# A four-layer graph network on one core: layer 2's logits two ticks earlier, a ring of 16 rows in layer 1, longer register loads, and two waits at the joints of stages

## The chip, the cores and the metric

The program runs on one core of a Trainium2 chip. The metric is device time in microseconds of one execution, median of three runs. Engines are named PE (TensorE), PEld (its weight load), DVE (VectorE), ACT (ScalarE), POOL (GpSimd) and SP (SyncE, which issues most transfers).

## The reference

Four layers over 6250 nodes of 256 numbers and 100000 edges sorted by target node (`dst`). Layers 1 and 2 are the ones that the change touches.

```python
h = relu(layernorm(x)); x = x + L0(h)     # attention over 4 heads, rows of node pairs
h = relu(layernorm(x)); x = x + L1(h)     # graph convolution:
#   h = h @ W; norm = deg^-0.5[src] * deg^-0.5[dst]; out[dst] += h[src] * norm
h = relu(layernorm(x)); x = x + L2(h)     # edge attention and a feed-forward block:
#   q, k, v = xn @ Wq + bq, ...; ep = edge_features @ We + be
#   scores = sum_c(q[dst] * (k[src] + ep)) * scale * edge_weight    (8 heads)
#   ex = exp(scores - segment_max(scores, dst)[dst])
#   out[dst] += ex * v[src], divided by the segment sum of ex
#   x = x + alpha * (out @ Wo + bo);  x = x + beta * (gelu(ln(x) @ W1 + b1) @ W2 + b2)
h = relu(layernorm(x)); x = x + L3(h)     # graph attention with edge features, 8 heads
```

## The kernel before, in words

The edges are cut into 832 steps of up to 128 edges (`NS`); a step belongs to one tile of 128 target nodes. In each edge stage POOL gathers the source rows of one step with one indirect transfer (L678 in layer 1, L1084 in layers 2 and 3), and PE adds them up per target node with a one-hot matrix (L763, L1302). A ring of PSUM banks takes the sums; ACT moves a bank to `acc` and clears the next (L797/L811, L1353/L1395).

Each engine runs its own list of instructions, written out by hand: `ticks` calls `body(it, u)` once per tick, and a tick starts one step. `U` ticks make one round of the hardware loop. An operation for a step `lag` ticks earlier is written as `quad(it, u, lag)` (one operation for four steps) or, for 16 steps together, as `group(it, u, tick, back)`. So the order on each engine is fixed by these numbers. What lets an operation start is a semaphore.

Layer 2 (`attention_edges` with `scored` true, tag e2) does for each four steps on DVE:

- L1259 adds the edge part to the gathered keys (waits for the gather's semaphore `s_got`),
- L1272, twice, multiplies by the queries that PE spread over the edges (L1323, tile `e_pq`),
- L1277 sums to logits,
- L1246 multiplies the gathered values by the exponentials `ex`. It is the last reader of the gathered rows: its semaphore `s_wgt` lets POOL gather four new steps into the ring `got` of 32 steps.

For each 16 steps (one group; 52 in all) DVE also runs a chain of small operations for the running maximum of every target node (`maxima`: L1106, L1139, L1145, then L1151, L1155, L1160, then L1166, L1172, L1174, L1178, L1183, L1189, L1193, L1198, L1206, L1211, L1217, L1222). In between PE is asked five times: L1332 transposes the logits into `e_pb`, L1335 gives `e_px` for L1166, L1339 for L1183, L1344 for L1217, L1348 for L1222. L1234 scales the running sum in its bank by the factor that results; it waits (`s_mm`) for all earlier L1302 of PE.

PE, ACT and DVE read addresses that depend on the graph from a table `steps` with a register load (`offsets`, L633); `IN_PE` is the number of registers that one load fills on PE.

Two joints between stages matter too. `run_flags` builds the flags of every step and stores them in device memory (`runs`, 8 stores of 426 KB) before the loads and the projection of layer 0. And after layer 2's edge stage the rows `xr`, whose room the edge stage had used, are loaded again (6.3 MB, `ldx`), then the weights of the feed-forward block (`ld3`).

## Time and profile before

| | |
|---|---|
| median of 3 runs | 5357.77 us (5353.85 to 5380.41) |
| the profiled execution's own time | 5348.71 us |
| its span | 5346.9 us |
| busy, share of the span | PE 65%, PEld 47%, DVE 60%, ACT 45%, POOL 56% |
| edge stage of layer 1 | first gather at 570.2, last at 1654.9 us |
| edge stage of layer 2 | first gather at 1908.9, last at 3331.0 us |
| edge stage of layer 3 | first gather at 3986.7, last at 5137.9 us |

The busy shares are means over stages with different limits: the three edge stages hold two thirds of the span, and each has to be read by itself. The profiled execution is 9 us under the median, within the spread of the runs.

### The profile page before, as it was taken

Reading aid. Unit: us, or ns where it says so; the run is one execution under the profiler, and the core shown is the slowest. Engines: PE = TensorE matmul, PEld = TensorE weight load, DVE = VectorE, ACT = ScalarE, POOL = GpSimd, SP = SyncE. Lnnn points to the kernel's source line nnn. Section 1 sums busy time; section 2 is a strip of 40 time slices with the busy share of each in tenths; the row PEclk is TensorE's granted clock in tenths of the full one; section 3 lists DMA queues with packets and bytes.
Section 4 is the critical chain, followed back from the end, with each engine's and each line's share of the span. In section 5 each row is a group of like instructions: output and inputs, shape, how many; then the busy total and the mean of one; then the engine's idle time right before and its main releaser. Section 6 shows DMA issues by size and latency. Waiting matters only on the chain. (4 is left out here: it accounts for less than half of the span.)

```text
span 5346.9 us, 90958 instructions
## 1 busy us (share of the span) xinstructions
PE 3467.7 (65%) x15000; PEld 2495.7 (47%) x15001; DVE 3201.2 (60%) x6949; ACT 2379.8 (45%) x6815; POOL 2970.1 (56%) x2869
## 2 busy tenths in 40 slices
PE   1042677777773877777777777489965777777750
PEld 0032455555552655545544455279953444444430
DVE  6434455555555568888888888352225555556649
ACT  2132445555552325555555555433333444444443
POOL 2144577777773046666666665220017777777736
PEclk9976888989896879899899998799986777777775
DMA  4321566666664266676666666100034444444431
GB/s 130 90 73 55 154 192 189 192 193 193 193 191 124 84 190 205 204 207 206 202 206 203 203 207 188 69 1 0 0 131 127 127 127 127 127 127 127 128 104 48
DMA packets 548133, 754.20 MB, mean 141 GB/s; under 512 B 203410, under 2 KB 421872, under 8 KB 547532
## 3 DMA queue, kind: packets, MB, share of 16 engines
q0 software_dynamic: 154832, 464.50, 30.7%
q1 hardware_dynamic: 393212, 288.80, 17.5%
q14 instruction: 67, 0.55, 0.0%
q8 instruction: 22, 0.36, 0.0%
HBM read 625.45 MB, written 129.11 MB: 141 GB/s over the span
## 5 line engine op out<-in xcount | busy, mean ns | idle before, releaser
L1302 PE MATMUL e_sum<-xr 128*128 128x264 f32 x3328 | 1278.9, 508 | 311.7 <-DVE e_sum L1234 122.4
L1084 POOL DMA_INDIRECT e_got<-t_kv,srct x832 | 912.9, 1097 | 510.8 <-DVE xr L1246 303.9
L1084 POOL DMA_INDIRECT e_got<-t_xp,srct x832 | 899.0, 1080 | 253.6 <-issue 253.6
L1395 ACT ACTIVATE acc<-e_sum x1664 | 647.3, 389 | 814.9 <-PE e_sum L1302 711.8
L678 POOL DMA_INDIRECT l_got<-t,srct x832 | 832.4, 1001 | 253.6 <-issue 151.2
L1302 PEld LDWEIGHTS e_sum<-xr 128*128 128x128 f32 x3328 | 699.3, 237 | 510.7 <-issue 417.1
L763 PE MATMUL l_sum<-l_got,l_sel 128*128 128x256 f32 x1664 | 638.0, 473 | 294.3 <-DMA l_got<-t,srct 245.1
L1323 PE MATMUL e_pq<-acc,xr 128*128 x1664 | 512.8, 438 | 118.6 <-DVE xr L1272 103.7
L811 ACT ACTIVATE acc<-l_sum x832 | 319.5, 384 | 539.0 <-PE l_sum L763 522.2
L763 PEld LDWEIGHTS l_sum<-l_got,l_sel 128*128 128x128 f32 x1664 | 289.2, 216 | 454.9 <-issue 448.0
L1323 PEld LDWEIGHTS e_pq<-acc,xr 128*128 128x128 f32 x1664 | 356.5, 222 | 243.2 <-issue 182.3
L1259 DVE TENSOR_TENSOR xr<-e_got,xr 128x1024 f32<-128x1024 f32 x208 | 252.7, 1215 | 167.9 <-DMA e_got<-t_kv,srct 167.8
L731 DVE CAST l_turned<-l_pr 128x512 bf16<-128x512 f32 x208 | 143.9, 692 | 330.6 <-PE l_pr L781 312.4
L1353 ACT ACTIVATE e_sum<-xr 128x264 f32 (+1 forms) x836 | 328.3, 393 | 15.0 <-POOL xr L1080 14.8
L1353 ACT ACTIVATE e_sum<-e_zeros 128x264 f32 (+1 forms) x836 | 327.1, 392 | 7.1 <-POOL e_zeros L1080 7.0
L797 ACT ACTIVATE l_sum<-l_zeros 128x256 f32 (+1 forms) x836 | 319.5, 382 | 11.4 <-POOL l_zeros L674 11.4
L1272 DVE TENSOR_TENSOR xr<-xr,e_pq 128x512 f32<-128x512 f32 x416 | 276.6, 674 | 13.0 <-PE e_pq L1323 6.7
L598 PE MATMUL p_pj_t<-ident,p_pj_z 128*128 128x128 f32 x392 | 82.3, 295 | 301.3 <-ACT p_pj_z L571 299.7
L1246 DVE TENSOR_TENSOR xr<-e_got,e_ex 128x1056 f32<-128x1056 f32 x208 | 261.4, 1257 | 0.0
L1246 DVE TENSOR_TENSOR xr<-e_got,xr 128x1056 f32<-128x1056 f32 x208 | 258.7, 1244 | 0.0
L1277 DVE TENSOR_REDUCE xr<-xr 128x32 f32<-128x1024 f32 x208 | 250.8, 1206 | 0.2
L1080 POOL MEMSET e_zeros<- 128x264 f32 x1 | 0.3, 318 | 431.6 <-POOLq L1976 431.6
(304 smaller groups left out, 5825.7 us busy)
## 6 DMA issues: line engine op xcount, KB each, us to landing
e_selt<-one_hot_rows SPq DMA_DIRECT2D x416, 128.0 KB, 2.2
l_ef<-in_edge_attr_dram SPq DMA_DIRECT2D x832, 32.0 KB
one_hot_rows<-l_turned SPq DMA_DIRECT2D x208, 128.0 KB
one_hot_columns<-l_selb SPq DMA_DIRECT2D x208, 128.0 KB
e_selb<-one_hot_columns SPq DMA_DIRECT2D x208, 128.0 KB, 3.0
l_got<-t,srct POOLq DMA_INDIRECT x832
layer_edge_part<-l_ep SPq DMA_DIRECT2D x52, 256.0 KB
xr<-layer_edge_part SPq DMA_DIRECT2D x52, 256.0 KB, 2.7
```

Source lines behind the costliest of these rows:

```text
L678: pool.indirect_dma_start(got[:, t % R, :], None, table, bass.IndirectOffsetOnAxis(k.src[:, t:t + 1], 0)).then_inc(s_got[t % R], 16)
L763: nc.tensor.matmul(banks[:, ds(at[0][u % IN_PE], D)], sel[:, u % 8, :], got[:, u % R, :], start=False, stop=True, skip_group_check=True).t ...
L797: clear = lambda at: nc.scalar.activation(banks[:, at], zeros[:, :], ACT.Copy).then_inc(s_clear, 1)
L811: nc.scalar.activation(k.acc[:, ds(slot, D)], banks[:, ds(last, D)], ACT.Copy).then_inc(s_acc, 1)
L1084: pool.indirect_dma_start(got[:, t % U, :], None, table, bass.IndirectOffsetOnAxis(k.src[:, t:t + 1], 0)).then_inc(s_got[t % U // 4], 16)
L1246: nc.vector.tensor_tensor(wgt[:, slot % RING:slot % RING + 4, :].rearrange("p s (h c) -> p s h c", h=H), got[:, slot:slot + 4, first:].rea ...
L1259: nc.vector.tensor_tensor(prod[:, slot % 8:slot % 8 + 4, :].rearrange("p s (h c) -> p s h c", h=H), got[:, slot:slot + 4, 0:D].rearrange(" ...
L1272: nc.vector.tensor_tensor(two, two, pq[:, m * 512:m * 512 + 2 * D], ALU.mult).then_inc(s_mul, 1)
L1302: nc.tensor.matmul(banks[:, ds(own_bank[0][a % IN_PE], AW)], sel[:, a % RING, :], wgt[:, a % RING, :], start=False, stop=True, skip_group_ ...
L1323: last = nc.tensor.matmul(pq[:, 2 * n * D // 2:2 * n * D // 2 + D], one_hot, k.acc[:, ds(tile + AW, D)], start=True, stop=True)
L1353: clear = lambda at: nc.scalar.activation(banks[:, at], zeros[:, :], ACT.Copy).then_inc(s_clear, 1)
L1395: nc.scalar.activation(k.acc[:, ds(slot, AW)], banks[:, ds(last, AW)], ACT.Copy).then_inc(s_acc, 1)
```

## The change

Four edits.

1. Layer 1: the ring of gathered rows has 16 places instead of 8; two gathers share one semaphore (which counts 32 for a pair).
2. Layer 2: `SOON = 2`. The group operations of `maxima`, the exponentials, L1246 (weights) and the copy of the column one-hots on ACT stand two ticks earlier; the first L1272 one tick, the second L1272 one tick, L1277 two ticks. L1259, L1234 and PE's sums L1302 keep their ticks.
3. `IN_PE` is 8 instead of 4: PE loads eight registers at once in all edge stages.
4. The flags' store is waited for only after layer 0's edge stage (the buffer `rf_f` lives until then), and the reload of `xr` goes out together with the weights of the feed-forward block instead of ahead of them.

```diff
-IN_ACT, IN_PE = 4, 4
+IN_ACT, IN_PE = 4, 8
...
-    U, R = 2 * G, 8
+    U, R = 2 * G, 16
...
-                                            ).then_inc(s_got[t % R], 16)
+                                            ).then_inc(s_got[t % R // 2], 16)
...
-                        pe.wait_ge(s_got[u % R], 16 * fills(it, u, U, R) + k.seen[u % R])
+                        pe.wait_ge(s_got[u % R // 2], 32 * fills(it, u, U, R) + k.seen[u % R // 2])
...
-                                 flags[:, :, :]).then_inc(s_st, 16)
-                sp.wait_ge(s_st, 16 * H)
+                                 flags[:, :, :]).then_inc(k.s_runs, 16)
...
-    LATE, RING = (8, 16) if scored else (24, 32)
+    LATE, RING, SOON = (8, 16, 2) if scored else (24, 32, 0)
...
         def group(it, u, tick, back):
 
 
+            u = u + SOON
...
-                    if scored and (q := quad(it, u, U - 8)):
+                    if scored and (q := quad(it, u, U - 10)):
...
-                    if g := group(it, u, LATE % G, 2 + LATE // G):
+                    if g := group(it, u - SOON, LATE % G, 2 + LATE // G):
...
-                    if q := quad(it, u, U + 2):
+                    if q := quad(it, u, U + 2 - SOON):
...
-                        if scored and (q := quad(it, u, 8 + m)):
+                        if scored and (q := quad(it, u, 7 + m)):
...
-                    if scored and (q := quad(it, u, 10)):
+                    if scored and (q := quad(it, u, 8)):
...
-                    if scored and (q := quad(it, u, U + 1)):
+                    if scored and (q := quad(it, u, U - 1)):
...
+        with nc.Block() as block:
+            @block.sync
+            def _(sp):
+                sp.wait_ge(k.s_runs, 16 * H)
...
-        load(nc, "ldx", [(xrv, k.x_dram.ap())])
...
-            load(nc, "ld3", [(wot[:, :, :], rows_of(wo)), (bot[:, :], spread(bo)), (wf1t[:, :, :], rows_of(wf1)),
+            load(nc, "ld3", [(xrv, k.x_dram.ap()), (wot[:, :, :], rows_of(wo)), (bot[:, :], spread(bo)), (wf1t[:, :, :], rows_of(wf1)),
```

What the numbers do to the order on DVE in layer 2's loop, around the end of the logits of a group (L1106 to L1160). The kernel before, from the addition L1259 of the group's last four steps on:

```order
L1259 TENSOR_TENSOR xr<-e_got,xr 128x1024 [waits e2_sdot,got7]
L1270 ISA [waits e2_skey]
L1272 TENSOR_TENSOR xr<-xr,e_pq 128x512 [waits e2_sq]
L1270 REGISTER_ALU [waits e2_skey]
L1272 TENSOR_TENSOR xr<-xr,e_pq 128x512 [waits e2_sq]
L68 REGISTER_ALU
L1246 TENSOR_TENSOR xr<-e_got,xr 128x1056 [waits e2_smm]
...
L1145 TENSOR_TENSOR xr<-xr,neg 128x128
L1096 ISA
L1257 REGISTER_ALU [waits got0]
L1259 TENSOR_TENSOR xr<-e_got,xr 128x1024 [waits e2_sdot,e2_sld0]
```

The same place in the changed kernel, whose lines are one lower in number (L1258 is L1259 above, and so on):

```order
L1258 TENSOR_TENSOR xr<-e_got,xr 128x1024 [waits e2_sdot,got7]
L1269 ISA [waits e2_skey]
L1271 TENSOR_TENSOR xr<-xr,e_pq 128x512 [waits e2_sq]
L68 REGISTER_ALU
L1245 TENSOR_TENSOR xr<-e_got,xr 128x1056 [waits e2_smm]
...
L1144 TENSOR_TENSOR xr<-xr,neg 128x128
L1149 ISA
L1150 SCALAR_TENSOR_TENSOR xr<-e_flags,e_pb 128x128 [waits e2_spe]
L1154 SCALAR_TENSOR_TENSOR xr<-e_flags,e_pb 128x128
L1095 ISA
L1256 REGISTER_ALU [waits got0]
L1258 TENSOR_TENSOR xr<-e_got,xr 128x1024 [waits e2_sdot,e2_sld0]
```

The weights (L1246, now L1245) moved ahead of one of the two multiplications, and the scan of the transposed logits (L1151, now L1150) follows the logits directly instead of after an addition, a scaling and a multiplication.

PE at the same place, before: the transpose L1332 follows all sums up to the scaled one, which waits for `sscaled` (DVE's L1234).

```order
L1302 MATMUL e_sum<-xr 128x264
L1331 ISA
L1332 MATMUL e_pb<-ident,xr 128x128 [waits e2_stat]
L633 ISA
L633 TENSOR_LOAD steps
L1297 REGISTER_ALU
L1299 REGISTER_ALU [waits e2_swgt,e2_ssel]
L1302 ISA [waits e2_sscaled,first]
```

In the changed kernel:

```order
L1331 MATMUL e_pb<-ident,xr 128x128 [waits e2_stat]
...
L1301 MATMUL e_sum<-xr 128x264
...
L1322 MATMUL e_pq<-acc,xr 128x256
...
L1301 MATMUL e_sum<-xr 128x264
...
L1301 ISA [waits e2_sscaled,first]
```

Two sums and the four matmuls of two steps' queries now stand between the transpose and the scaled sum.

## Rows read from the trace of the kernel before

**Rows 1.** Busy time by engine in layer 2's steady part (columns in its header)

```profile
core 0: us, PE busy (x) PEld busy (x) DVE busy (x) ACT busy (x) POOL busy (x), PEclk, DMA share, GB/s
2050.00:3300.00 1250.00, 893.91 (x3263) 631.44 (x3261) 1039.76 (x1815) 674.08 (x1898) 798.26 (x724) 0.91 0.69 204
```

**Rows 2.** Groups by line: the gathers of layers 2, 3 and 1

```profile
L1084 POOL DMA_INDIRECT e_got<-t_kv,srct x832 | 912.9, 1097 | 510.8 <-DVE xr L1246 303.9 <-issue 206.9
L1084 POOL DMA_INDIRECT e_got<-t_xp,srct x832 | 899.0, 1080 | 253.6 <-issue 253.6
L678 POOL DMA_INDIRECT l_got<-t,srct x832 | 832.4, 1001 | 253.6 <-issue 151.2 <-PE l_sum L763 102.4
```

**Rows 3.** Waits of DVE, 2050 to 3300 us: total, times, longest

```profile
DVE xr L1259 <- DMA e_got<-t_kv,srct: 139.6, 53, 3.6
DVE e_heads L1166 <- PE e_px L1335: 47.3, 38, 2.4
```

**Rows 4.** Timeline of DVE, one group of layer 2 (start, duration)

```profile
2700.66 1.23 DVE L1259 TENSOR_TENSOR xr<-e_got,xr 128x1024 f32<-128x1024 f32 x1 [2.69 <-DMA e_got<-t_kv,srct]
2702.02 1.28 DVE L1272 TENSOR_TENSOR xr<-xr,e_pq 128x512 f32<-128x512 f32 x2
...
2706.17 0.29 DVE L1145 TENSOR_TENSOR xr<-xr,neg 128x128 f32<-128x128 f32 x1
...
2708.45 0.41 DVE L1151 TENSOR_TENSOR_SCAN xr<-e_flags,e_pb 128x128 f32<-128x128 f32 x1
...
2713.45 0.21 DVE L1166 COPY e_heads<-e_px 8x64 f32<-8x64 f32 x1 [1.15 <-PE e_px L1335]
...
2714.94 0.15 DVE L1174 TENSOR_TENSOR_SCAN e_chain<-e_heads 8x15 f32<-8x15 f32 x1
...
2717.61 1.23 DVE L1246 TENSOR_TENSOR xr<-e_got,xr 128x1056 f32<-128x1056 f32 x1
...
2728.24 1.23 DVE L1259 TENSOR_TENSOR xr<-e_got,xr 128x1024 f32<-128x1024 f32 x1 [3.13 <-DMA e_got<-t_kv,srct]
```

**Rows 5.** Timeline of POOL: first and last of four gathers there

```profile
2719.11 0.94 POOL L1084 DMA_INDIRECT e_got<-t_kv,srct  x1 [2.19 <-DVE xr L1246]
...
2723.59 1.22 POOL L1084 DMA_INDIRECT e_got<-t_kv,srct  x1 [0.30 <-issue]
```

**Rows 6.** Timeline of PE in the same group

```profile
2703.81 0.61 PE L1302 MATMUL e_sum<-xr 128*128 128x264 f32 x2
...
2705.12 0.61 PE L1302 MATMUL e_sum<-xr 128*128 128x264 f32 x2
2706.51 0.33 PE L1332 MATMUL e_pb<-ident,xr 128*128 128x128 f32 x1 [0.78 <-DVE xr L1145]
...
2715.15 0.41 PE L1339 MATMUL e_px<-e_chain,hmask_t 8*128 8x34 f32 x2 [1.10 <-DVE e_chain L1174]
```

**Rows 7.** Timeline of PE in an earlier group, then its clock

```profile
2509.12 1.12 PE L1323 MATMUL e_pq<-acc,xr 128*128 x4 [2.57 <-DVE xr L1272]
2510.09 0.85 PE L1302 MATMUL e_sum<-xr 128*128 128x264 f32 x2
...
2512.43 1.09 PE L1302 MATMUL e_sum<-xr 128*128 128x264 f32 x2
...
2510.00:2512.00 2.00, 2.00 (x7) 1.58 (x6) 1.87 (x2) 0.93 (x3) 0.95 (x1) 0.58 0.39 117
```

**Rows 8.** Register loads on PE, 2050 to 3300 us (ns min/median/max)

```profile
L633 PEldq TENSOR_LOAD <-steps x362: 502/506/527, 2052.4 to 3296.8; - x181
```

**Rows 9.** Timeline at the flags' store: its issues, then the next loads, their first reader

```profile
204.47 16.80 SPq L961 DMA_DIRECT2D runs<-rf_f  x8
229.42 0.41 SPq L1426 DMA_DIRECT2D w0t<-in_L_gnn_weight_dram  x1
...
234.85 0.42 DVE L1813 TENSOR_TENSOR tmp<-w0t,att 128x256 f32<-128x256 f32 x1 [30.41 <-PEq L1422]
```

**Rows 10.** Timeline after layer 2's edge stage: reload of `xr`, weights, first reader

```profile
3371.14 0.33 SPq L1426 DMA_DIRECT2D xr<-rows_kept  x1
3390.60 0.38 SPq L1426 DMA_DIRECT2D wot<-in_L_gnn_Wo_dram  x1
...
3400.47 0.43 SPq L1426 DMA_DIRECT2D beta_<-in_L_gnn_beta_dram  x1
3403.55 6.91 PEld L1471 LDWEIGHTS fgfp<-shift,wf1t 128*128 128x128 f32 x32 [33.92 <-issue]
```

More of the change, by code:

```diff
@@ L820, in _ @@
                 act.wait_ge(s_acc, NS + 1)
-    for n in range(R):
-        k.seen[n] += 16 * (NS // R)
+    for n in range(R // 2):
+        k.seen[n] += 32 * (NS // R)
 def layer0_edges(nc, k, xr, src, dst, t0, al0):
@@ L923, in _, with run_flags @@
             ticks(dve, NT, 7, 1, body)
-def run_flags(nc, k):
+def run_flags(nc, k, keep):
     R, S = NS // CF, CF
     with ExitStack() as c:
-        sb = lambda name, shape, dt=F32: c.enter_context(nc.sbuf_tensor(name, shape, dt))
-        keys = [sb(f"rf_k{n}", [R, S, P]) for n in range(3)]
-        flags = sb("rf_f", [R, S, RW])
-        s_ld, s_v, s_st = (c.enter_context(nc.semaphore(n)) for n in ("rf_ld", "rf_v", "rf_st"))
+        flags = keep.enter_context(nc.sbuf_tensor("rf_f", [R, S, RW], F32))
+        keys = [c.enter_context(nc.sbuf_tensor(f"rf_k{n}", [R, S, P], F32)) for n in range(3)]
+        s_ld, s_v = (c.enter_context(nc.semaphore(n)) for n in ("rf_ld", "rf_v"))
         with nc.Block() as block:
@@ L1064, in body @@
                         sp.dma_start(selb[:, n, :], k.selb_dram.ap()[:, ds(f * (4 * P), 4 * P)]).then_inc(s_selb[n], 16)
-                    if g := group(it, u, 1, 0):
+                    if g := group(it, u - SOON, 1, 0):
                         b, par, pair = g
@@ L1235, in body @@
                                                 ).then_inc(s_scaled, 1)
-                    if q := quad(it, u, U + 2):
+                    if q := quad(it, u, U + 2 - SOON):
                         f, slot, t = q
                         if slot % G == 0:
-                            dve.wait_ge(s_ex, it * 2 + (u - 2) // G - 1)
+                            dve.wait_ge(s_ex, it * 2 + (u - 2 + SOON) // G - 1)
                         wait(dve, s_mm, t + 4 - RING)
@@ L1360, in body @@
                 def body(it, u):
-                    if scored and (q := quad(it, u, U + 1)):
+                    if scored and (q := quad(it, u, U - 1)):
                         f, slot, t = q
                         n = slot // 4 % 4
-                        act.wait_ge(s_selb[n], 16 * (it * 2 + (u - U - 1) // G + 1))
+                        act.wait_ge(s_selb[n], 16 * (it * 2 + (u - U + 1) // G + 1))
                         wait(act, s_mm, t + 4 - RING)
@@ L1831, in gnn_kernel @@
         walk_tables(nc, k, src, dst, edge_weight, x, xr)
-        run_flags(nc, k)
+        k.s_runs = c.enter_context(nc.semaphore("runs_kept"))
+        s01 = c.enter_context(ExitStack())
+        run_flags(nc, k, s01)
         t0, al0 = table("t0", D + H0), table("al0", H0)
-        s01 = c.enter_context(ExitStack())
         w1t = s01.enter_context(nc.sbuf_tensor("w1t", [P, KT, D], F32))
```

## The prediction

> **What bounds the kernel now.** I read the program by stages, since each edge stage may have another limit, and asked of each edit whether it touches what ends last in its own stage.
>
> First the groups by line, for the gathers. In layers 1 and 3 the idle time of POOL ahead of its gathers is the same 253.6 us for 832 of them, 0.305 us each, whatever is named as its end [rows 2]. That is POOL's own gap between two gathers. Gather plus gap is 1.001 + 0.305 = 1.306 us per step in layer 1, and 832 of these are the 1086 us between the first gather and the end of the last. So POOL runs without a pause in both layers: a wait on a full ring does not show. Only in layer 2 has POOL another 257 us (510.8 - 253.6), with L1246 named as releaser: there it waits for DVE [rows 2].
>
> Then layer 2's steady part. DVE is busy 1039.76 of 1250 us, 83%, POOL 64%, PE 72% [rows 1]. The waits of DVE name two causes: 139.6 us in 53 waits of L1259 for gathered rows, and 47.3 us of L1166 for PE's L1335 [rows 3]. 45 groups lie in that window, so a group takes 27.6 us, of which 3.1 go to the first wait and 1.05 to the second.
>
> The timeline of one group then shows why DVE waits for rows although POOL is idle a third of the time: it is a loop. L1259 starts at 2700.66 and again, for the same four of the 16 steps, at 2728.24, 27.58 us later [rows 4]. Between lie: DVE's list up to the end of L1246, 2718.84 (18.18 us); POOL's start, 2719.11 (0.27); four gathers to 2724.81 (5.70) [rows 5]; and 3.43 us until the rows have landed and L1259 starts. These four make the period. DVE's list behind L1246 fits into the 9.4 us that POOL and the transfer take, with 3.13 us to spare, which is the wait. So in layer 2 only what stands between that L1259 and that L1246 counts; the rest of DVE's work and PE's queue count only as far as they delay these.
>
> **The change, part by part.**
>
> *Layer 1's ring.* POOL never waits there, so a deeper ring removes nothing: 0. The pair makes PE wait for the second gather of two, one step (1.3 us) at the start of the stage; the last pair's second gather was waited for anyway. The end is set by POOL: 0. What hides it is POOL's unbroken list; were that gone, the price is one step.
>
> *Eight registers.* Eight loads of 0.506 us per group become four (362 in 45 groups) [rows 8]: 2 us per group of PE's sequencer. In layers 1 and 3 POOL sets the pace: 0. In layer 2 PE waits for DVE, and none of the dropped loads stands between an answer of PE and the DVE instruction that I find critical below, but for one that is now missing there and is inside the numbers used. I take 0.
>
> *Two ticks.* I walk the stretch L1259 to L1246, 18.18 us, with the new order.
> - One of the multiplications L1272 falls behind L1246: 1.28 / 2 = 0.64 us, of which some hundredths lie over its neighbour: -0.60 [rows 4].
> - The wait of L1166 for L1335, 1.15 us in this group [rows 4] and 1.05 in the mean [rows 3]: in the new order a weights operation, a multiplication and a sum stand between L1234, which lets PE go on, and L1166. The first two alone are 1.23 + 0.64 = 1.87 us [rows 4]; PE needs a sum of 0.61 [rows 6] and a small matmul. It goes: -1.05.
> - L1151 now follows L1145 at once. L1145 ends at 2706.46, PE's L1332 runs from 2706.51 to 2706.84 [rows 4, 6]. PE is ready by then: the last thing ahead of it hangs on the multiplication three microseconds earlier. Handing over costs some 0.05 each way: +0.44, a new wait in each group.
> - L1183 follows L1178 without the multiplication between them. L1174 ends at 2715.09, PE's answer L1339 at 2715.56 [rows 4, 6]: 0.5 with the handing over, some of it under a small operation: +0.35.
> - L1234 needs all sums up to its group, and two of them now stand behind L1332 with a query matmul between. A sum, the queries and a sum took 2703.81 to 2705.73, 1.92 us [rows 6]. DVE has two scans, an addition and a multiplication there, 2 x 0.41 + 1.23 + 0.64 = 2.69 us [rows 4], 2.6 with the overlaps. At full clock: 0. In another group the same three took 2510.09 to 2513.52, 3.43 us, with a granted clock of 0.58, that is mostly 1.2 GHz, after PE had sat idle for 2.57 us [rows 7]. Then L1234 comes 3.43 - 2.6 = 0.85 us late. The mean clock of the stretch is 0.91 [rows 1], so 18% of the time is at the low level. PE will sit idle 2.5 us right ahead of L1332, so I take a third of the groups: +0.3.
>
> The sum is -0.60 - 1.05 + 0.44 + 0.35 + 0.3 = -0.56 us for a group. The waits that appear behind L1246 (L1222 for L1348) are free, as they lie in the 3.13 us. The gathers themselves I leave at 5.70 + 3.43: the same rows, the same DVE work beside them. 51 groups: -29 us. What is late next is still the same landing: L1259 goes on waiting, some 2.9 us per group.
>
> *Clock, the rule beside the row.* The Trainium skill, "TensorE: Matmul & The Clock Gate", Part 1, says that the default state is the throttled one and that activity releases it. The rows agree in kind: after an idle stretch the same work took 3.43 for 1.92 us [rows 6, 7]. By it every group's L1234 would come 0.85 late, the group would gain 0.0 instead of 0.56 (-0.56 - 0.3 + 0.85), and the whole change 7 us, the edge of rival 2; with the other answers late too it is rival 3.
>
> *SP's list in layer 2.* The column one-hots' transfer moves two ticks up and its reader too; the row one-hots' stay. SP waits there for ACT's copy of three quads earlier, as before: 0. On ACT both copies now fall in one tick; ACT is busy 54% [rows 1] and PE's queries are read two ticks later: 0.
>
> *The flags' store.* SP's eight issues end at 221.27, the next load goes out at 229.42, its reader starts at 234.85 [rows 9]. At most the 8.15 us go. But the eight stores hold SP for 16.8 us, so the queue is full; the loads line up behind the rest of the stores, and their data come after it. Then only part of the 5.4 us from issue to reader is saved, near 3. The later block that waits for the store costs under 1 with nothing to wait for. I take -3 (from -7 to 0).
>
> *The reload of `xr`.* 19.46 us from its issue to the next, then 12.95 to the first reader, with ten issues up to 3400.9 [rows 10]. The issues go under the reload; the bytes of the weights stay, by their shapes 2.6 MB (two of 256 x 1024 floats, one of 256 x 256, two rows spread over 128 partitions). At the rate of the reload (128 x 12544 floats are 6.4 MB, in 19.5 us) they need 8 us: 27.5 and some 2 for the last landing, against 32.4: I take -4 (from -10, the issues, to 0).
>
> Beside it stands a rule. The Trainium skill, "DMA: Bandwidth & Descriptors", on queues, rings and completion order, says that each DMA engine consumes a queue's descriptors in ring order. By it both of SP's edits save issue and latency but no byte; without it the two would give 18 and not 7.
>
> **The sum.** -29 - 3 - 4 = -36 us against the profiled execution's own 5348.7 (span 5346.9): 5312.7, or 0.7%. The median shown is 9 us higher, so 5322.
>
> **Rivals.**
> 1. *The new waits weigh less and the loop loosens* (0.17). Without the L1234 wait, and with gathers that land a microsecond sooner because POOL's bursts spread, the period falls towards DVE's own work: 23.0 us busy (1039.76 / 45.25) and 1.3 of new waits behind one another. With 24.5 the gain is 3.1 x 51 = 158, with half of it 80. For it: POOL has 257 us of slack. Against it: the four gathers and landing are 9.1 us and the list before them 17.6, whatever else happens. Time 5200 to 5290.
> 2. *Nothing to be seen* (0.27). L1332's answer, L1339's and the L1234 wait take back the 1.65: the group gains under 0.4, the two joints 7. Time 5331 to 5350.
> 3. *Slower* (0.11). PE idles longer ahead of L1332 and runs at the low level from there in nearly all groups: L1234 waits 0.85, the answer of L1339 comes behind a slow query matmul, another 0.9, L1332 itself 0.1 more. 1.85 - 0.3 against the -0.56: +1.0 x 51 = +50, less 7: near 5400. It decides from 0.86 us of added wait per group on, that is when more than 4 in 10 groups are slow at both places.
> 4. *The ring or the loads do something* (in the above, 0.05): only if layer 1's stage were shorter than 1080 us.
>
> **Numbers.** Forecast as worked out (0.45; its own range 5300 to 5340). The measurement tells about 0.5%, 27 us, from no change. The forecast lies at -36 with some 10 of spread, so about 0.37 of its 0.45 is faster by over 0.5%; with rival 1 0.55. Same 0.34, slower 0.11. The range, 5262 to 5352, takes in half of rival 1 and nearly all of rival 2.
>
> **What would show it.** In the profile after: the group period in layer 2 near 27.0; the wait of the addition for its rows still there, 2.5 to 3 us; no wait of the heads' copy (now L1165) for PE; new waits of DVE for PE before the scan L1150 (0.4), before L1182 (0.4) and sometimes before L1233; POOL's idle in layers 1 and 3 at 253.6 as before, and their stages as long; `w0t`'s reader some 3 us earlier; 28 us from the reload to L1471's successor. If DVE's wait for rows has vanished, rival 1 holds; if L1233 waits a microsecond in most groups, rival 3.

## The result and the profile after

The changed kernel took 5375.68 us (median of 18 runs, 5357.51 to 5383.25) against 5359.24 for the kernel before (18 runs, 5342.80 to 5380.41): a ratio of 1.0027, with a 95% interval of 1.0016 to 1.0037. It is 0.3% slower, where 0.7% faster was forecast, and the median lies above the stated range. The profiled execution took 5379.3 us, its span is 5377.5. Of all executions behind this document one, of the version with the earlier matmul below, was slow (5717.62 us) and is left out of its ratio.

The first and the last gather of each edge stage, in a view by tile, cut the span into pieces. First the kernel after, layer 1, then layers 2 and 3 (after the count: the shortest, median and longest in ns, then the first and last start in us):

```profile
L678 POOL DMA_INDIRECT l_got<-t,srct x832: 942/946/1462, 567.4 to 1640.4; - x167
...
L1083 POOL DMA_INDIRECT e_got<-t_kv,srct x832: 940/946/1987, 1898.3 to 3356.0; - x167
L1083 POOL DMA_INDIRECT e_got<-t_xp,srct x832: 942/946/2042, 4017.1 to 5168.2; - x167
```

The same view of the kernel before:

```profile
L678 POOL DMA_INDIRECT l_got<-t,srct x832: 942/946/1466, 570.2 to 1654.9; - x167
...
L1084 POOL DMA_INDIRECT e_got<-t_kv,srct x832: 940/946/2019, 1908.9 to 3331.0; - x167
L1084 POOL DMA_INDIRECT e_got<-t_xp,srct x832: 942/946/2042, 3986.7 to 5137.9; - x167
```

Layer 1 went from 1084.7 to 1073.0 us, layer 2 from 1422.1 to 1457.7, layer 3 from 1151.2 to 1151.1. Ahead of layer 1 the span lost 2.8 us, between layers 1 and 2 it gained 3.9, from layer 2's last gather to layer 3's first 5.4, and 0.3 at the end: -2.8 - 11.7 + 3.9 + 35.6 + 5.4 - 0.1 + 0.3 = +30.6, the difference of the two spans. It is more than the 16 us between the medians, as each profile is a single execution: the one before lies 11 us under its median of 18, the one after 4 over. The loss is in layer 2 and right behind it.

Layer 2's steady part, by engine (columns as in [rows 1], which answers to it), and the waits of DVE in it, which answer to [rows 3]:

```profile
2050.00:3300.00 1250.00, 951.94 (x3181) 647.90 (x3182) 1041.14 (x1765) 652.14 (x1858) 720.48 (x707) 0.84 0.67 200
```

```profile
DVE e_fac L1221 <- PE e_px L1347: 118.2, 45, 2.8
DVE e_ini L1182 <- PE e_px L1338: 27.9, 44, 1.3
DVE xr L1150 <- PE e_pb L1331: 19.7, 44, 0.6
DVE e_sum L1233 <- PE e_sum L1301: 9.1, 9, 1.1
```

Between the additions L1258 of 36 groups a group took 27.60 us before and takes 28.34 now. Both waits of [rows 3] are gone: the heads' copy L1165 waits no more, and the addition waits for its rows 7 times in the whole run. In their place stands one wait in every group that the prediction had called free: L1221 for PE's L1347, 118.2 / 45 = 2.63 us.

What holds that answer up is read from three timelines of one group (start, duration). DVE first:

```profile
2725.75 1.23 DVE L1245 TENSOR_TENSOR xr<-e_got,xr 128x1056 f32<-128x1056 f32 x1
2726.90 0.20 DVE L1205 TENSOR_SCALAR e_rise<-e_chain,xr 8x1 f32<-8x1 f32 x1
2727.02 0.67 DVE L1271 TENSOR_TENSOR xr<-xr,e_pq 128x512 f32<-128x512 f32 x1
2727.72 1.22 DVE L1276 TENSOR_REDUCE xr<-xr 128x32 f32<-128x1024 f32 x1
2728.86 0.21 DVE L1210 SCALAR_TENSOR_TENSOR e_diag<-ident,e_drop 8x8 f32<-8x8 f32 x1
2728.99 0.27 DVE L1216 TENSOR_TENSOR xr<-xr,e_pb 128x128 f32<-128x128 f32 x1
2732.08 0.17 DVE L1221 TENSOR_SCALAR e_fac<-e_px 128x8 f32<-128x8 f32 x1 [2.82 <-PE e_px L1347]
2732.16 1.22 DVE L1258 TENSOR_TENSOR xr<-e_got,xr 128x1024 f32<-128x1024 f32 x1
```

ACT in the same group:

```profile
2727.20 0.20 ACT L1379 ACTIVATE e_drop<-e_rise 8x1 f32<-8x1 f32 x1 [5.11 <-DVE e_rise L1205]
2727.39 0.39 ACT L1394 ACTIVATE acc<-e_sum  x1
2727.68 0.39 ACT L1352 ACTIVATE e_sum<-xr 128x264 f32 x1
```

PE in the same group:

```profile
2723.29 1.03 PE L1322 MATMUL e_pq<-acc,xr 128*128 x4
...
2728.20 0.71 PE L1301 MATMUL e_sum<-xr 128*128 128x264 f32 x2 [1.22 <-ACT e_sum L1352]
2729.45 2.07 PE L1322 MATMUL e_pq<-acc,xr 128*128 x4 [0.54 <-issue]
2731.45 0.59 PE L1347 MATMUL e_px<-e_diag,xr 8*128 8x8 f32 x2
```

L1210 is done at 2729.07, but PE takes it up at 2731.45. Ahead of L1347 in PE's order stand a sum and the query matmuls. The sum waits for a clear of its bank, the clear L1352 stands in ACT's order behind the exponential L1379, and that waits for DVE's L1205; ACT has stood in front of it for 5.11 us. Then come 0.54 us for which the profile names only "issue", and the queries, 2.07 us where the same four matmuls took 1.03 earlier in the group. The granted clock of the two stretches (the column ahead of the last two) is 1.00 and 0.50, 2.4 and 1.2 GHz:

```profile
2723.30:2724.30 1.00, 1.00 (x6) 0.90 (x5) 1.00 (x1) 0.00 (x0) 0.95 (x1) 1.00 0.66 204
2729.45:2731.45 2.00, 2.00 (x5) 1.17 (x5) 0.00 (x0) 2.00 (x6) 1.40 (x2) 0.50 0.76 253
```

DVE meanwhile has only L1216 to do. Before, a multiplication L1272 of 0.67 us stood behind L1217 as well, and PE had finished its queries when L1211 came. This is the timeline of PE before, at that place:

```profile
2718.96 1.03 PE L1323 MATMUL e_pq<-acc,xr 128*128 x4
2720.06 0.71 PE L1302 MATMUL e_sum<-xr 128*128 128x264 f32 x2
2721.48 0.38 PE L1348 MATMUL e_px<-e_diag,xr 8*128 8x8 f32 x2 [0.71 <-DVE e_diag L1211]
```

There PE waited for DVE. The two ticks turned it round: the sum and the query matmuls of a later quad now run between the moment when L1210 is done and L1347.

A balance of DVE for a group, from the rows of each kernel (busy time of the window and its waits, divided by the number of groups in it; "rest" is what is left of the measured period, the small gaps between dependent instructions):

| kernel | period | busy | waits for rows | other waits | rest |
|---|---|---|---|---|---|
| before | 27.60 | 22.96 | 3.08 | 1.18 | 0.38 |
| after | 28.34 | 23.60 | 0.00 | 4.01 | 0.73 |

The second thing it shows is 1.0 us of DVE's own: busy +0.64 and rest +0.35. Before, weights L1246 stood between the second multiplication and the reduction L1277; now L1276 follows the multiplication that it reads at once. In the profile it starts 0.04 after that one's end (L1271 at 2706.34 for 0.68, L1276 at 2707.06), where L1277 started some 0.07 before the end of L1246. Four such places make 0.4 of the 1.0; the durations of DVE's instructions, added up one by one, rose by only 0.12 a group, so the rest is overlap and gaps at other places. Taken together, all that DVE has in a group besides the wait for rows grew from 24.52 to 28.34, by 3.82 us, and the wait for rows could give back only its 3.08.

At the two joints the steps came out as forecast. The next load after the flags' store and its first reader, which answer to [rows 9]:

```profile
204.48 17.06 SPq L960 DMA_DIRECT2D runs<-rf_f  x8
222.29 2.42 SPq L1425 DMA_DIRECT2D w0t<-in_L_gnn_weight_dram  x1
...
232.60 0.43 DVE L1812 TENSOR_TENSOR tmp<-w0t,att 128x256 f32<-128x256 f32 x1 [28.15 <-PEq L1421]
```

The load goes out 7.1 us earlier and its reader starts 2.25 earlier. And the reload, which answers to [rows 10]:

```profile
3403.18 0.33 SPq L1425 DMA_DIRECT2D xr<-rows_kept  x1
3403.56 0.43 SPq L1425 DMA_DIRECT2D wot<-in_L_gnn_Wo_dram  x1
...
3406.20 15.48 SPq L1425 DMA_DIRECT2D wf2t<-in_L_gnn_W_dram  x1
...
3431.58 6.96 PE L1470 MATMUL fgfp<-shift,wf1t 128*128 128x1 f32 x32 [30.62 <-PEq L1421]
```

From the reload to the first reader are 28.4 us instead of 32.4: the issues stand in a full queue (15.48 for one), as the bytes of the reload go first.

### The profile page after: what moved, and what is told of

It is laid out like the page before. It is cut to its first block and busy times, and to the rows that moved or that the text cites. A ratio compares the mean times of both kernels' runs of the same rounds, so it can differ in the third digit from the quotient of the medians.

```text
span 5377.5 us, 90053 instructions
## 1 busy us (share of the span) xinstructions
PE 3483.7 (65%) x15000; PEld 2530.0 (47%) x15001; DVE 3234.6 (60%) x6949; ACT 2372.1 (44%) x6815; POOL 2900.3 (54%) x2869
## 5 line engine op out<-in xcount | busy, mean ns | idle before, releaser
L1301 PE MATMUL e_sum<-xr 128*128 128x264 f32 x3328 | 1306.2, 514 | 300.3 <-ACT e_sum L1352 171.5
L1083 POOL DMA_INDIRECT e_got<-t_kv,srct x832 | 855.3, 1028 | 603.8 <-DVE xr L1245 395.1
L1083 POOL DMA_INDIRECT e_got<-t_xp,srct x832 | 898.9, 1080 | 253.5 <-issue 253.5
L678 POOL DMA_INDIRECT l_got<-t,srct x832 | 820.6, 986 | 253.7 <-issue 181.4
L763 PE MATMUL l_sum<-l_got,l_sel 128*128 128x256 f32 x1664 | 579.4, 455 | 361.4 <-DMA l_got<-t,srct 327.8
L1322 PE MATMUL e_pq<-acc,xr 128*128 x1664 | 557.1, 468 | 64.7 <-issue 34.3
L763 PEld LDWEIGHTS l_sum<-l_got,l_sel 128*128 128x128 f32 x1664 | 305.7, 217 | 444.7 <-issue 428.2
L1322 PEld LDWEIGHTS e_pq<-acc,xr 128*128 128x128 f32 x1664 | 378.4, 235 | 190.3 <-issue 121.7
L1352 ACT ACTIVATE e_sum<-xr 128x264 f32 (+1 forms) x836 | 328.1, 393 | 15.3 <-POOL xr L1079 15.2
L1352 ACT ACTIVATE e_sum<-e_zeros 128x264 f32 (+1 forms) x836 | 327.2, 392 | 7.1 <-POOL e_zeros L1079 7.0
L1271 DVE TENSOR_TENSOR xr<-xr,e_pq 128x512 f32<-128x512 f32 x416 | 282.0, 679 | 13.8
L1258 DVE TENSOR_TENSOR xr<-e_got,xr 128x1024 f32<-128x1024 f32 x208 | 253.3, 1218 | 16.1 <-DMA e_got<-t_kv,srct 15.9
L1245 DVE TENSOR_TENSOR xr<-e_got,e_ex 128x1056 f32<-128x1056 f32 x208 | 261.1, 1255 | 0.0
L1245 DVE TENSOR_TENSOR xr<-e_got,xr 128x1056 f32<-128x1056 f32 x208 | 259.0, 1246 | 0.2 <-PE e_sum L1301 0.2
L1276 DVE TENSOR_REDUCE xr<-xr 128x32 f32<-128x1024 f32 x208 | 253.8, 1220 | 7.2
```

What stands on the lines that cost most here:

```text
L678: pool.indirect_dma_start(got[:, t % R, :], None, table, bass.IndirectOffsetOnAxis(k.src[:, t:t + 1], 0)).then_inc(s_got[t % R // 2], 16)
L763: nc.tensor.matmul(banks[:, ds(at[0][u % IN_PE], D)], sel[:, u % 8, :], got[:, u % R, :], start=False, stop=True, skip_group_check=True).t ...
L1083: pool.indirect_dma_start(got[:, t % U, :], None, table, bass.IndirectOffsetOnAxis(k.src[:, t:t + 1], 0)).then_inc(s_got[t % U // 4], 16)
L1245: nc.vector.tensor_tensor(wgt[:, slot % RING:slot % RING + 4, :].rearrange("p s (h c) -> p s h c", h=H), got[:, slot:slot + 4, first:].rea ...
L1271: nc.vector.tensor_tensor(two, two, pq[:, m * 512:m * 512 + 2 * D], ALU.mult).then_inc(s_mul, 1)
L1276: nc.vector.tensor_reduce(lg[:, slot // G, slot % G * H:(slot % G + 4) * H], prod[:, slot % 8:slot % 8 + 4, :].rearrange("p s (h c) -> p ( ...
```

## Experiments

The theory after the result was: **the factor's wait**, L1221 for L1347, made by PE's and ACT's orders, costs what the change lost, and without it the change gains. Its rivals: the **clock** (PE idles more and all its answers are slower: the mean granted clock fell from 0.91 to 0.84), and **the rows' loop** (the two ticks don't shorten what stands between the use of a slot and its next gather, so that what is won at one wait is lost at the next). Each kernel is compared with the kernel before on the same chip, whose median stands behind "against". Periods, waits and lengths of stages come from one profiled execution of each, which lay between 20 us under (factor read later) and 24 us over (weights first) the kernel's median, so differences of stages below some 20 us are weak evidence by themselves.

### One edit, and all but one

Edit 2 alone: the kernel before with `SOON = 2` and everything that hangs on it. And the changed kernel with the same lines undone:

```
-    LATE, RING = (8, 16) if scored else (24, 32)
+    LATE, RING, SOON = (8, 16, 2) if scored else (24, 32, 0)
...
-                    if q := quad(it, u, U + 2):
+                    if q := quad(it, u, U + 2 - SOON):
```

> The kernel before with the second edit alone (logits, exponentials and weights two ticks earlier in layer 2); ring of 8, four registers, joints as before. Theory: the two ticks put the answer of PE for the factor (L1348, read by L1222) behind two sums that wait for ACT and behind the query matmuls of two steps, so DVE waits some 2.6 us per group there, the group takes 28.3 instead of 27.6 us, and the kernel is 35 to 43 us slower than before. Rival: the eight registers or the ring made layer 2 slower; then this kernel shows a group of 27.0 to 27.6 us and lies between -30 and 0 us.

> The changed kernel with the second edit undone: ring of 16 in pairs, eight registers, both joints. Theory: 18 to 25 us faster than before: 3 at the flags, 11 in layer 1 (the gathers' mean fell from 1001 to 986 ns), some 2 at the reload, and layer 2 with its old group of 27.6 us. Rival: layer 1's gain came from elsewhere or is chance; then -3 to -8 us.

Edit 2 alone: 5400.48 us against 5361.80, ratio 1.0074 (1.0059 to 1.0089), group period 28.42. All but it: 5344.00, ratio 0.9967 (0.9955 to 0.9980), period 27.87. Edit 2 alone has the new wait; without edit 2 DVE's largest wait is that for rows again, as one row of each shows:

```profile
DVE e_fac L1223 <- PE e_px L1349: 113.3, 44, 2.7
```

```profile
DVE xr L1257 <- DMA e_got<-t_kv,srct: 140.8, 60, 3.6
```

So the two ticks cost 39 us and the rest gives 18, both about as expected (35 to 43, and 18 to 25). From layer 2's first to its last gather edit 2 alone took 1460.2 us, the kernels in the old order 1422.1 to 1431.8 (seven profiles); from there to layer 3's first gather 665.0 against 652.3 to 657.6. That is some 30 and 9.

The ring in pairs alone, then the pairs with a ring that stays at 8:

```
-    U, R = 2 * G, 8
+    U, R = 2 * G, 16
-                                            ).then_inc(s_got[t % R], 16)
+                                            ).then_inc(s_got[t % R // 2], 16)
-                        pe.wait_ge(s_got[u % R], 16 * fills(it, u, U, R) + k.seen[u % R])
+                        pe.wait_ge(s_got[u % R // 2], 32 * fills(it, u, U, R) + k.seen[u % R // 2])
```

> The kernel before with the first edit alone, the ring of 16 rows in pairs in layer 1. Theory: POOL's gathers in layer 1 get shorter in the mean (986 for 1001 ns) since DVE's instructions fall otherwise beside them, and layer 1 ends 11 us earlier: -8 to -12 us. Rival (as predicted): layer 1 keeps its 1086 us, 0 +/- 3 us.

> The kernel before with the pairs of gathers on one semaphore in layer 1, but the ring left at 8 rows. The ring of 16 in pairs took 6 to 17 us from layer 1. If the depth does it: 0 here, the gathers' mean stays at 1001 ns, or POOL waits for the first time. If the pace of PE by pairs does it (other instructions beside the gathers): 990 to 995 ns, -5 to -10 us.

With 16 rows: 5354.65 against 5361.80, ratio 0.9985 (0.9976 to 0.9995), layer 1 from first to last gather 1078.5 us. With 8: 5352.81 against 5363.60, 0.9974 (0.9964 to 0.9985), 1074.1 us. The five profiles without pairs in this study have 1083.4 to 1089.9. So a few microseconds come from the pairs, and the depth shows nothing of its own. POOL's gap stays at 253.6 and 253.8 us for 832 gathers; what shrinks is the mean of a gather, 1001 to 993 and 987 ns.

The registers, and the two joints:

```
-IN_ACT, IN_PE = 4, 4
+IN_ACT, IN_PE = 4, 8
```

> The kernel before with eight registers per load on PE alone. As predicted: 0 +/- 5 us; PE's sequencer does half the loads and nobody waits for it. Rival: the loads were part of PE's lateness in layer 2, -10 to -20 us.

> The kernel before with the fourth edit alone, both joints. From the changed kernel's trace: the flags' reader 2.3 us earlier, the reload's reader 3 to 4 us earlier: -5 to -7 us. The prediction had 7.

The registers alone: 5359.63 against 5363.60, 0.9993 (0.9983 to 1.0003): nothing. Yet they lower PE's mean granted clock from 2050 to 3300 us, to 0.87 where the kernels with four registers in the old order have 0.90 and 0.91 (0.86 in the kernel with all but edit 2), and no time went with it. This is the window with the registers alone:

```profile
2050.00:3300.00 1250.00, 919.65 (x3240) 665.50 (x3239) 1031.82 (x1799) 673.34 (x1890) 798.15 (x719) 0.87 0.70 203
```

The store waited for late and the weights issued behind the reload, without the other edits: 5370.82 against 5373.11, 0.9991 (0.9981 to 1.0000). Its profile has `w0t`'s reader at 233.72, 1.13 us earlier; the expected 5 to 7 us lie inside the interval, and so does nothing.

### Taking the factor's wait away in three ways

Later reading: DVE takes the factor one tick later, with an addition, a multiplication and a weights operation more ahead of it.

```
-                    if g := now(1, 0, 2):
+                    if g := now(2, 0, 2):
```

> The changed kernel, but L1221 stands after the next addition, multiplication and weights operation on DVE, one tick later, so that PE's answer has 3 us more. Theory (loop): the wait of 118 us in 45 groups goes, but DVE then waits again for gathered rows, since the stretch from the addition to the weights operation still takes 18.8 us, and with 0.3, 5.4 and 3.4 us behind it the group takes 27.8 us: 25 us faster than the changed kernel, near 5350. Rival (the wait was all that was lost): the group falls by its whole 2.6 us to 25.7, 130 us faster, near 5245.

5345.27 us against 5361.80, ratio 0.9973 (0.9962 to 0.9985), period 27.75. The factor's wait is gone, and its time only in part. A time near 5350 had been expected, on the theory that the rows take over, and near 5245 if the wait had been all that was lost. DVE's largest wait now, and two of the smaller ones:

```profile
DVE xr L1271 <- PE e_pq L1322: 86.0, 73, 1.5
DVE e_ini L1182 <- PE e_px L1338: 21.1, 45, 1.3
...
DVE xr L1258 <- DMA e_got<-t_kv,srct: 14.2, 19, 1.8
```

So the time is near the expected one, but it is not the rows that take over. PE's queries have become late: in PE's order they stand behind the same blocked sum as L1347 did.

An earlier matmul: L1347 goes ahead of the tick's query matmuls.

```
+                    if scored and (g := group(it, u, 15, 1)):
+                        ...
+                        nc.tensor.matmul(px[:, 192:192 + H], sel0[:, :], diag[:, :], start=True, stop=True).then_inc(s_pe, 1)
                     for m in range(2):
                         if q := quad(it, u, 5 + m):
```

> The changed kernel, but PE does the factor's matmul (L1347) ahead of the query matmuls of that tick. If the query matmuls in front are what L1221 waits for, its wait falls from 2.6 us per group to under 1, the first query multiplication behind it waits up to 0.6 instead, and the kernel is 40 to 60 us faster than the changed one. If the clears of ACT are, L1221 still waits over 1.5 us and the gain is under 25.

5343.08 against 5363.04, ratio 0.9964 (0.9950 to 0.9978). The factor costs 20.6 us in 46 waits instead of 118.2, so what stood ahead of L1347 in PE's order is what DVE waited for. The queries again take over:

```profile
DVE xr L1271 <- PE e_pq L1326: 87.1, 81, 1.6
DVE e_ini L1182 <- PE e_px L1342: 23.0, 45, 0.9
DVE e_fac L1221 <- PE e_px L1306: 20.6, 46, 0.8
```

An earlier clear: ACT's exponential L1379 goes behind the tick's move and clear.

```
-                    if g := group(it, u, 14, 1):
-                        ...
-                        nc.scalar.activation(drop[:, :], rise[:, :], ACT.Exp).then_inc(s_drop, 1)
...
                         clear(ds(clean, AW))
+                    if g := group(it, u, 14, 1):
+                        ...
+                        nc.scalar.activation(drop[:, :], rise[:, :], ACT.Exp).then_inc(s_drop, 1)
```

> The changed kernel, but ACT computes the factor's exponential (L1379, which waits for DVE's L1205) behind the bank it moves and clears in that tick instead of ahead of it. Theory: ACT stands 5 us per group in front of that exponential while PE's next sums wait for the clears behind it; with the order turned round, PE's wait for ACT (66.9 us in 45 groups) falls below 20, DVE's wait before L1221 from 118 to some 60, and the kernel is 25 to 50 us faster than the changed one, 5325 to 5350. Rival: the query matmuls in front of L1347 make the wait by themselves; then DVE's wait stays over 90 and the time within 12 us of the changed kernel.

5335.02 against 5363.04, ratio 0.9947 (0.9933 to 0.9961), period 27.30: the best of the three, as it frees the queries too. The expected 5325 to 5350 us were met. No wait of the queries is left among DVE's largest; the rows come back:

```profile
DVE e_fac L1221 <- PE e_px L1347: 33.7, 46, 1.1
DVE e_sum L1233 <- PE e_sum L1301: 33.3, 41, 1.1
DVE xr L1258 <- DMA e_got<-t_kv,srct: 27.2, 50, 1.6
```

The same move in the kernel before, whose exponential stands alike (4.20 us there for the same group):

> The kernel before with ACT's exponential for the factor behind the bank it moves and clears in its tick; nothing else. If ACT's place in front of that exponential costs only since the two ticks (PE then meets it with the query matmuls still to do ahead of the factor), this is 0 +/- 6 us against before. If it cost as much before, this kernel gains 15 us or more by itself, and the changed kernel's loss is not explained by it.

5397.98 against 5373.11, ratio 1.0047 (1.0032 to 1.0061): slower, where no change was expected. Layer 2 is not: 1427.1 us, within the 1422.1 to 1431.8 of the old order. The loss is in layer 3, where the same line of code moved the exponential too: 1189.8 us, against 1151.2 in the kernel before and 1168.2 in the one with the joints alone, which was profiled on the same chip. POOL's gap there is unchanged, and its gathers take longer (after the bar: busy us, mean ns, idle before):

```profile
L1084 POOL DMA_INDIRECT e_got<-t_xp,srct x832 | 937.5, 1127 | 253.7 <-issue 253.7
```

The same line with the joints alone:

```profile
L1082 POOL DMA_INDIRECT e_got<-t_xp,srct x832 | 915.8, 1101 | 253.7 <-issue 253.7
```

832 x (1127 - 1101) ns are 22 us, near the 25 between the medians; against the 1080 of [rows 2] it would be 39. The exponential stands late in layer 3 in all versions below but the last, too. So in the old order ACT's place gives nothing in layer 2, where rows bound it: the blocked clear only costs with edit 2 in.

### Why the gains don't add: the rows' loop

Both remedies together (the two easiest to join: the exponential late and the factor read later), then with covers as well: the scans L1150 and L1154 and the start values L1182 moved behind the addition L1258 of their tick, so that PE's answers come under it.

```
-                    if g := now(8, 2):
+                    if g := now(*((9, 1) if scored else (8, 2))):
...
-                    if g := now(12, 2):
+                    if g := now(*((13, 1) if scored else (12, 2))):
```

> Both: the exponential behind ACT's bank work, and L1221 one tick later. Theory: neither L1221 nor the query multiplication (1.9 us per group in the kernel with L1221 later alone) waits long; what binds is again the loop of the gathered rows, 18.0 + 0.3 + 5.4 + 3.4 = 27.1 us per group: 5305 to 5325, with a wait for rows of about 1.5 us per group. Rival: PE stays behind for another reason and the time is that of the better of the two single edits.

> As drop_fac, and in addition the scan L1150 and the start values L1182 each stand behind the next addition L1258, so that PE's answers are covered. Theory: 1.1 us of waits leave the stretch between the addition and the weights operation, the loop becomes 26.0 us per group: 45 to 60 us faster than drop_fac's 27.1 us, near 5260. Rival: the two moved operations hold up what follows them (PE's L1334, L1343), and nothing or under 20 us is gained over drop_fac.

Both remedies: 5367.54 against 5363.04, 1.0013 (1.0002 to 1.0023), worse than either alone, where 5305 to 5325 were expected. With the covers: 5340.20, 0.9953 (0.9939 to 0.9967), where the expectation was near 5260. In both the wait for rows has grown back; this is the covers' row:

```profile
DVE xr L1258 <- DMA e_got<-t_kv,srct: 106.5, 103, 2.4
```

The balance of DVE, as above:

| kernel | period | busy | waits for rows | other waits | rest |
|---|---|---|---|---|---|
| all but edit 2 | 27.87 | 22.98 | 3.14 | 1.37 | 0.38 |
| factor read later | 27.75 | 23.57 | 0.32 | 3.25 | 0.61 |
| exponential late | 27.30 | 23.75 | 0.59 | 2.25 | 0.71 |
| both | 27.86 | 23.51 | 1.79 | 1.87 | 0.69 |
| covers | 27.43 | 23.69 | 2.34 | 0.60 | 0.80 |
| weights first | 27.31 | 23.58 | 0.00 | 2.96 | 0.77 |
| weights first, covers | 25.26 | 23.69 | 0.00 | 0.73 | 0.84 |

Whatever was taken from PE's answers came back as a wait for rows, down to 27.3. That both together have 27.86 and the exponential late alone 27.30 lies in the loop as well: in the quad where the rows land last before their addition (2.95 and 3.03 us), the four gathers take 5.95 us in the mean with both and 5.40 with the one. Why they do is open. The loop is the one that the prediction found: from an addition to the end of the weights operation that frees the four slots for the same quad of the next group are, with the covers, 17.6 to 18.4 us in the mean of three of the four quads of a group (17.9 to 18.5 before), then 0.27 to 0.9 for POOL to start, 5.5 to 5.7 for four gathers and 3.0 to 3.5 until the next addition. The two ticks moved the weights past one multiplication, not past an addition. One more tick does that: the weights operation ahead of the addition of its tick.

```
-                    if q := quad(it, u, U + 2 - SOON):
+                    if q := quad(it, u, U - 1 if scored else U + 2):
```

> The kernel with ACT's exponential behind its bank work, and in layer 2 the weights operation L1245 one more tick up, ahead of the addition and the first multiplication of its tick. Theory (the loop of gathered rows still sets the pace): every quad's place is free 1.8 us sooner, so the group falls from 27.3 to 25.5 or 26 us and the time from 5335 to 5250 to 5290; DVE's wait for rows (27 us in 46 groups) vanishes and POOL waits less. Rival (the answers of PE set it): the added wait of L1245 for ACT's exponential eats it, the group stays at 27.0 to 27.5 us, time 5325 to 5340.

> The same with the scan, the start values and the factor behind their covers, as in the kernel covers (5340 us). If the loop of the rows was what kept that kernel from gaining, it now gains: group 24.5 to 25.5 us, 5200 to 5260, below the one without covers by 20 to 50 us. If not, it is no faster than the one without covers.

With the exponential late but no covers: 5336.04 against 5363.60, 0.9945 (0.9932 to 0.9959), where 5250 to 5290 were expected if the rows' loop alone set the pace. DVE waits for no rows any more (the stretch in the loop is 11.8 to 15.4 us), and the period is the same, since PE's answers stand in for them (from 2050 to 3200 us):

```profile
DVE e_ini L1182 <- PE e_px L1338: 78.2, 42, 2.6
DVE xr L1245 <- ACT xr L1379: 23.2, 42, 0.6
```

With all of it, covers and later factor: 5236.10 against 5363.60, ratio 0.9746 (0.9730 to 0.9763), period 25.26. It is the version that beats both kernels, by 2.5%. Its windows and its largest wait of DVE, from 2050 to 3200 us:

```profile
2050.00:3200.00 1150.00, 897.06 (x3274) 603.51 (x3273) 1078.57 (x1824) 669.38 (x1912) 805.08 (x730) 0.92 0.75 223
```

```profile
DVE xr L1245 <- ACT xr L1379: 24.8, 45, 0.6
```

DVE is busy 94% there. And PE's mean clock is back at 0.92 without anything done for it, and at 0.93 (2050 to 3300 us) in the version without covers, which gained only 0.5%. So the mean clock didn't set the pace: high, it brought nothing there, and low, it cost nothing with the eight registers alone. What it costs within the chain is another thing. The queries ahead of L1347 took 2.07 instead of 1.03 us in the group shown, so up to 1.0 of the 2.63 us can be the low clock's; no run takes it away by itself. The same version with the exponential ahead of the bank work again:

> The fastest kernel (wgt_first_covers, 5236 us) with ACT's exponential put back ahead of its bank work. The factor is read late here and the rows' loop has room, so only PE's lateness for queries can still show: if ACT in front of the exponential delays PE by a mechanism of its own, 20 to 50 us slower than 5236; if the covers hide it, within 8 us.

5248.33 against 5373.11, 0.9766 (0.9753 to 0.9779), period 25.88. By the profiles the blocked clear costs 0.6 us a group even there, 30 us in layer 2 (1330.3 against 1300.3), and the queries wait again (L1271 for PE's L1322, 30.7 us in 25 waits from 2050 to 3300 us). The times show little of it: 20 to 50 us were expected, and the two versions, each against the kernel before on its own chip, differ by 0.2%, with intervals that overlap. Layer 3, whose exponential moved back as well, was 10.9 us shorter. So in the fast version the clear's price is shown by the profiles alone.

## Why the prediction was wrong

- **Layers 1 and 3 run at POOL's pace.** This held: the idle time ahead of the gathers was 253.5 to 253.8 us in both layers in all 17 profiles. What I took from it, that they stay as long, did not: the gathers' own mean moved between 979 and 993 ns in layer 1 with the pairs and between 999 and 1007 without, and between 1059 and 1127 in layer 3, where POOL's code is the same in all.
- **The ring at 0** was mis-sized by 7 to 11 us: rival 4's gain exists, through the pairs and not the depth, and not through a wait on a full ring.
- **Eight registers at 0** held (0.9993, 0.9983 to 1.0003).
- **The loop of rows as layer 2's bound** held before and named the right thing, but the prediction then walked its 18.18 us alone. Of the gains, the wait of L1165 did go.
- **+0.44 and +0.35 and +0.3 for PE's answers.** Measured 19.7 / 44 = 0.45, 27.9 / 44 = 0.63 and (9.1 + 1.7) / 44 = 0.25 (the 1.7 is L1233's wait for ACT): the sum is 1.33 against 1.09.
- **"The waits that appear behind L1246 (L1222 for L1348) are free, as they lie in the 3.13 us".** This is the step that failed. I gave that wait no size. It is 2.63 us. With 1.0 of lost overlap and gaps of DVE's own, which had no term, and what the other waits changed, DVE's list grew by 3.82 us a group against 3.08 of slack. The slack is used up, DVE's list with PE's answers in it is the loop, and each further tenth counts in full. In place of -0.56 a group came +0.74, and with some 9 us behind layer 2's last gather the term is +39 (edit 2 alone) and not -29 us. The sign was lost here: with the factor's matmul moved ahead and nothing else, the ratio is 0.9964, and without edit 2 it is 0.9967, the same within their intervals. So freed of this wait, the two ticks cost nothing that can be measured, and they gain nothing either.
- **Why it had no size.** The step looked at what PE does between L1234 and L1332, and not at PE's order behind L1344. There the queries move from ahead of the factor's operands to between them and L1348, and the sum ahead of them hangs on ACT's exponential and so on DVE's L1206. The text gave ACT's order 0 because ACT is busy 54%; an engine that stands in front of a wait for 5 us is not busy, and everything behind it is late all the same.
- **Flags -3, reload -4.** The profile after has -2.25 and -4.0, the run of both together 0.9991 (0.9981 to 1.0000), that is 0 to 10 us. The Trainium skill, "DMA: Bandwidth & Descriptors", on queues, rings and completion order, says that each DMA engine takes a queue's descriptors in ring order. The rows side with it: one issue stood 15.48 us behind the reload's descriptors, and the readers came as early as bytes allow, not issues.
- **Rival 3, slower,** had the right sign and the wrong place: it priced L1234 and L1339 at a low clock, which took 0.25 and 0.63. The low clock did come, at L1322 ahead of L1347 (2.07 for 1.03 us), but as one part of a chain. In the versions with other orders the mean clock rose again.
- **Rival 1, the loop loosens,** was priced at a period of 24.5 and a gain of 158 us. The last version reached 25.26 and 127 us, but it took one tick more, three covers and ACT's order.

The parts sum to 39 - 5 (joints) - 7 to -11 (pairs) - 0 to -4 (registers) = +19 to +27 against a measured +16 between the medians (9 to 20 by the interval of the ratio); each part has an interval of 5 to 8 us to either side, which covers the remainder. What the profiles don't settle is why a gather's duration follows the pairs. That POOL's gathers run longer when SP issues other transfers beside them is only argued, no run took those transfers away.

## What to carry to other kernels

A wait is free only up to the slack that covers it: when a change adds a wait behind the critical stretch, give it a size and set it against that slack, together with every lost overlap. Read each engine's order around a moved step, the idle ones too: an instruction that stands in front of a late operand holds back every clear and move behind it. And where two loops are nearly as long, removing one shows next to nothing until both are shortened: here 0.5% with PE's answers covered, 0.5% with the rows' loop shortened, and 2.5% with both. All three hold the 0.3% that the other three edits give, so against the kernel without edit 2 they are worth 0.1, 0.2 and 2.2%.

## What the runs showed of the hardware

- A gather's mean duration differs between kernels whose POOL code is the same. In layer 3, with POOL's gap at 253.5 to 253.7 us, the mean went from 1059 ns (factor read later) to 1127 (exponential late, old order), with a median of 947 and 948: single ones take up to 2.05 us. That moves the stage by 57 us, more than most edits here. Those two kernels changed DVE's or ACT's order in layer 3; in the five whose edits leave layer 3 as it was (the kernel before, edit 2, the ring, the pairs and the joints alone) it is 1074 to 1101 ns, 23 us. So a ratio of 0.997 between two such kernels says little of an edit's own worth unless the stage's gathers are compared too. That the phase of other transfers does it is a guess.
- The same four query matmuls took 1.03 and 2.07 us within one group, the second time after PE had waited 1.22 and 0.54 us, at a granted clock of 1.00 and 0.50. That of the steady part was 0.84 in the mean, against 0.91 before and 0.92 in the fastest version, and 0.87 with nothing but eight registers per load, at an unchanged time.
- The reduction of the logits starts 0.04 us after the end of the multiplication that it reads, and some 0.08 before the end of the weights operation, which it doesn't read. Four such pairs in a group of 28 us are easily overlooked.
